# Batch 1's last three expert blocks moved from beside batch 3's second maxima to ahead of them, with filler products in their place

### Which function is being tuned?

```python
x = x + _L0_xattn_ref(_layernorm(x, axis=-1), ctx_1024, ctx_1024, mask_BxSxS2_bk1)
x = x + _L0_ffn_ref(_layernorm(x, axis=-1), L0_ffn_w1, L0_ffn_conv_w, L0_ffn_conv_b, L0_ffn_w2)
x = x + _L1_xattn_ref(_layernorm(x, axis=-1), ctx_1024, ctx_1024, L1_xattn_Wq, ...)
x = x + _L1_ffn_ref(_layernorm(x, axis=-1), L1_ffn_centroids, L1_ffn_Wp, L1_ffn_bp, L1_ffn_W1, ...)

# _L1_ffn_ref, its end
routing_logits = -dist / math.sqrt(CURVATURE)
top_v, top_i = jax.lax.top_k(routing_logits, TOP_K)
top_w = jax.nn.softmax(top_v, axis=-1)
comb = jnp.sum(jax.nn.one_hot(top_i, E, dtype=x.dtype) * top_w[..., None], axis=2)
h = jax.nn.gelu(jnp.einsum('bnd,edf->bnef', x, W1) + b1, approximate=False)
y = jnp.einsum('bnef,efd->bned', h, W2) + b2
out = jnp.einsum('bne,bned->bnd', comb, y)
```

### What was edited?

Batch 1's 45 steps now all stand ahead of period 3's maxima: 11 instead of 9 after the second query, 17 instead of 10 after the query's transposes, and none in the maxima. These blocks use PSUM banks 0 and 1 for themselves and bank 2 for their outputs, as all blocks numbered below EARLY do, so the scores of the maxima wait for the Gelu and the copy of all of them. Beside the maxima of period 3 TensorE gets two products of 128x512 that nothing reads after each of the first 11 steps (periods 0 and 1 have them already, period 2 has none). The wait for sort 2's BASE_STEP moves to batch 2's first block, and the store of batch 0 stands behind all four stores of batch 1's slots in SyncE's program.

```diff
-EARLY = 12
-SLOT_WORK = [slot_steps(0, SLOT_TILES), slot_steps(0, EARLY) + slot_steps(EARLY, SLOT_TILES), slot_steps(0, SLOT_TILES)]
+EARLY = SLOT_TILES
+SLOT_WORK = [slot_steps(0, SLOT_TILES), slot_steps(0, SLOT_TILES), slot_steps(0, SLOT_TILES)]
...
     1: [((3, "conv_2"), 1), ((3, "conv_3"), 2), ((3, "hidden_1"), 2), ((3, "hidden_3"), 2), ((3, "norm2"), 8),
-        ((3, "query"), 2), ((3, "query1"), 9), ((3, "key_features"), 10)]
-       + [((3, f"max_{n}"), 1) for n in range(9)] + [((3, "shift"), 45)],
+        ((3, "query"), 2), ((3, "query1"), 11), ((3, "key_features"), 17)],
...
             load_slots(1)
-            for n in range(EARLY // LOAD_TILES):
+            for n in range(-(-EARLY // LOAD_TILES)):
                 store_slots(1, n)
             store(0)
-            for n in range(EARLY // LOAD_TILES, LOADS):
+            for n in range(-(-EARLY // LOAD_TILES), LOADS):
                 store_slots(1, n)
...
-                        if (m, k) in ((0, 1), (1, EARLY)):
-                            wait(pe, sort, m + 1, BASE_STEP)
+                        if (m, k) == (0, 1):
+                            wait(pe, sort, 1, BASE_STEP)
+                        elif (m, k) == (2, 0):
+                            wait(pe, sort, 2, BASE_STEP)
...
                         wait(pe, slot_g, 1, EARLY)
-                        wait(pe, slot_out, 1, EARLY // LOAD_TILES)
+                        wait(pe, slot_out, 1, -(-EARLY // LOAD_TILES))
                     for n in range(3 * TILES):
                         token_scores(b, 1, n)
...
-                        if p < 2 and n < 3 * TILES - 1:
+                        if p != DENSE - 1 and n < 3 * TILES - 1:
 
                             keep_busy(2, 6)
```

### Where does the old version spend its time?

The page is one execution under the profiler, slowest core; times in us unless marked ns, Lnnn a source line. Parts: engine busy times, 40 slices in busy tenths (PEclk is TensorE's granted clock), DMA queues, the critical chain, the costliest instruction groups (busy, mean ns, idle before and its releaser), DMA issues.

```text
span 497.6 us, 10566 instructions
## 1 busy us (share of the span) xinstructions
PE 457.8 (92%) x3770; PEld 257.7 (52%) x3770; DVE 349.7 (70%) x1117; ACT 284.5 (57%) x500; POOL 109.2 (22%) x147
## 2 busy tenths in 40 slices
PE   5999998999999999979899999999988889898995
PEld 1324433342445343234535888247976239795775
DVE  6889778699589779868877536136778244734786
ACT  2366537635844771862577445846456775448762
POOL 4710301040310104055100600082106410006110
PEclk9999999999999999999999999999999999899999
DMA  7793100000100000003000111210002410011000
GB/s 203 183 315 101 39 1 3 0 22 0 41 1 0 1 3 21 1 11 108 5 1 1 46 43 39 79 33 13 22 29 80 123 39 22 10 37 47 13 21 23
DMA packets 31978, 22.19 MB, mean 45 GB/s; under 512 B 5672, under 2 KB 28472, under 8 KB 31928
## 3 DMA queue, kind: packets, MB, share of 16 engines
q1 hardware_dynamic: 29528, 17.90, 12.5%
q0 software_dynamic: 1536, 3.15, 2.1%
q10 hardware_dynamic: 864, 0.47, 0.4%
HBM read 13.98 MB, written 7.54 MB: 43 GB/s over the span
## 4 chain that ended last, share of the span: by engine, by line
PE 61%; DVE 23%; ACT 12%; issue 2%; POOL 1%; DMA 1%; ACTq 0%; DVEq 0%; POOLq 0%
PE ps L1974 9%; DVE q_feat L1591 9%; PE ps L2035 5%; PE ps L2043 4%; ACT probs L956 4%; PE ps L2021 3%; PE ps L1808 3%; PE ps L2018 3%; PE ps L2074 2%; PE ps L2057 2%; PE ps L1962 2%; PE ps L1961 2%; DVE top L1643 2%; PE ps L1964 2%; PE ps L1963 2%
## 5 line engine op out<-in xcount | busy, mean ns | idle before, releaser
L1591 DVE TENSOR_REDUCE q_feat<-ps 128x6 f16<-128x924 f32 (+1 forms) x96 | 93.2, 1015 | 30.6 <-PE ps L2074 19.8
L956 ACT ACTIVATE probs<-ps 128x1024 f32<-128x1024 f32 x80 | 79.9, 1029 | 21.0 <-PE ps L2021 11.9
L1808 PE MATMUL ps<-ones,ident 128*128 128x512 f16 x171 | 48.5, 396 | 6.7 <-DVE minus_round L1187 4.7
L1974 PE MATMUL ps<-ew,hidden 128*128 x360 | 51.0, 287 | 1.0 <-ACT hidden L890 1.0
L1974 PEld LDWEIGHTS ps<-ew,hidden 128*128 128x128 f32 x360 | 44.4, 194 | 3.0 <-issue 2.0
L1961 PE MATMUL ps<-tile_hot,eb_rows 128*128 128x128 f16 x180 | 39.7, 221 | 3.2 <-ACT slot_t L871 3.1
L871 ACT ACTIVATE slot_t<-ps 128x256 f16<-128x256 f16 x45 | 17.2, 383 | 41.0 <-PE ps L1948 41.0
L1962 PE MATMUL ps<-slot_t,ew_hi 128*128 128x128 f16 x180 | 39.9, 222 | 0.2
L946 ACT ACTIVATE q_op<-ps 128x512 f16<-128x512 f16 x32 | 19.0, 594 | 36.1 <-PE ps L2095 36.1
L1963 PE MATMUL ps<-slot_t,ew_hi 128*128 128x128 f16 x180 | 39.6, 220 | 0.0
L1964 PE MATMUL ps<-slot_t,ew_lo 128*128 128x128 f16 x180 | 39.5, 219 | 0.0
(11 more groups left out here) (334 smaller groups left out, 1009.7 us busy)
## 6 DMA issues: line engine op xcount, KB each, us to landing
slot_rows<-slots_in SPq DMA_DIRECT2D x9, 256.0 KB, 3.3
slots_out<-hidden SPq DMA_DIRECT2D x9, 256.0 KB, 2.3
hidden<-moe_w_dram SPq DMA_DIRECT2D x1, 2048.0 KB, 9.9
slots_in<-slot_rows SPq DMA_DIRECT2D x2, 960.0 KB, 7.0
out_dram<-y_sum SPq DMA_DIRECT2D x4, 256.0 KB, 2.7
x_in<-x_dram SPq DMA_DIRECT2D x3, 256.0 KB, 2.9
slot_rows<-slots_in SPq DMA_DIRECT2D x3, 192.0 KB, 3.9
slots_out<-hidden SPq DMA_DIRECT2D x3, 192.0 KB, 2.1
```

The lines of the kernel that those rows point to most:

```text
L956: nc.scalar.activation(probs[:, slot:slot + 2, :], bank(2 * (k % 2), 2).rearrange("p (c t) -> p c t", c=2), ACT.Exp).then_inc(exped[l].sem, 1)
L1591: nc.vector.tensor_reduce(shift[:, :, h0:h0 + n], scores.rearrange("p s (h k) -> p s h k", k=KEYS), AX_X, ALU.max, negate=True).then_inc(m ...
L1808: nc.tensor.matmul(bank(i), ident16[:], ones16[:].unsqueeze(1).broadcast_to([P, TILES, P]), start=True, stop=True)
L1974: mm = nc.tensor.matmul(slot_out_bank(m, k)[:, at:at + D], slot_hidden[:, k % 2, c], ew2_flat[:, c * D:][:, bass.ds(first_of[m, k], D)], s ...
```

### How long did it take before?

| | us |
|---|---|
| time, median of 3 runs (lowest, highest) | 505.11 (504.26, 506.3) |
| the profiled execution, own time | 499.34 |
| its span | 497.6 |
| TensorE busy | 457.8 (92%) |
| VectorE busy | 349.7 (70%) |
| ScalarE busy | 284.5 (57%) |
| GpSimd busy | 109.2 (22%) |

### What happened to the run time?

Slower: a run takes 1.5% more time than it did.

| | before | changed |
|---|---|---|
| time, median of 4 runs (lowest, highest), us | 504.69 (502.94, 506.3) | 511.02 (510.1, 511.86) |
| the profiled execution, own time, us | 499.34 | 511.86 |
| its span, us | 497.6 | 510.1 |
| its mean granted clock | 0.997 | 0.980 |

The ratio of the two kernels over their runs is 1.0147, with a 95% interval of 1.0107 to 1.0187: 7.4 us slower (5.4 to 9.4). The medians in the table lie 6.3 us apart, which is inside that interval. A second set of runs of the same two kernels gave 1.0117 (1.0072 to 1.0162), 5.9 us. Ratios leave out runs in the slow state, among them one of the kernel before that took 1087.2 us. The two profiled executions lie 12.5 us apart, which is more than the change costs: 2.8 us of it arose before period 3 and 2.1 us after it, where each trace has dips of the clock in places of its own.

What follows compares the result with a forecast made beforehand. TensorE was taken to set the pace up to the ranks, VectorE afterwards. Blocks +5.9 us less 1.7 us of waits gave +4.2 us, 505.1 to 509.3; predicted 509.2 us, range 506.6 to 511.4.

Steps and rivals of the forecast that it cites:

- The path: Where the change acts, TensorE sets the pace up to the ranks and VectorE afterwards, in the second maxima.
- the maxima's term: In period 3's second maxima, VectorE's waits for scores shrink once the blocks are gone: 1.7 us back.
- TensorE is the late engine ahead of the ranks, and each moved block adds its full time: Ahead of the ranks VectorE stood idle 2.0 us for TensorE, so each moved block adds 1.96 us to the chain.
- The block's price, 3 x 1.96 = 5.9 us: Blocks 12 to 14 put ahead of the ranks, at the 1.96 us between neighbouring down products: +5.9 us.
- Some of the 1.0 us that TensorE had free might be filled: In the 14.1 us before the ranks TensorE has 1.0 us free, behind a ScalarE copy; little of it filled.
- The maxima give back 1.7 of 1.9 us: In the second maxima VectorE waits 1.9 us in five pieces for scores; at most that returns, say 1.7 us.
- The filler should cost nothing, as no row shows a lowered clock there: The 22 filler products beside 1 us reductions in the maxima should cost nothing and give nothing.
- The earlier gather of batch 1 ends no wait of the chain: Batch 1's earlier gather ends no wait of the chain; no time was counted for it.
- The strongest way to no loss: clock lost near the maxima that fillers give back: Near the maxima, 3 us of clock regained meet 3.0 us of cost; time stays 505 us (same 0.10, faster 0.04).

### Why the prediction had the sign right and the size too small

The prediction added 5.9 us for the three blocks ahead of the ranks and took off 1.7 us for the maxima, +4.2 us in all. In the traces the same two terms are +6.8 and +0.8 us. The path was right; the maxima's term had the wrong sign.

The main cause of the slower time: on TensorE the three blocks now stand ahead of the rank products that VectorE's sort waits for, and VectorE's wait for them grew from 2.0 to 8.8 us. With the same work, but the rank products moved ahead of the three blocks' last nine steps, the kernel took 504.25 us, 1.0007 times the kernel before (0.9974 to 1.0039), where the changed kernel took 1.0147 and 1.0117 times that in two sets of runs. In the traces the stretch from the choices to batch 2's blocks grew by 7.6 us: 6.8 us ahead of the sort and 0.8 us in the maxima. With the rank products moved up it is 2.0 us longer than before, and the runs of that kernel had a somewhat higher mean clock (0.989 to 0.997, against a median of 0.986), so that the time flatters it a little.

- **TensorE is the late engine ahead of the ranks, and each moved block adds its full time.** Right. With three quarters of the products of the three blocks left out, VectorE's wait for the ranks fell from 8.8 to 6.5 us and the time from 511.0 to 508.0 us (509.9 in the second set).
- **The block's price, 3 x 1.96 = 5.9 us.** Too low by 0.9 us. It was read from the distance of two down products in the undisturbed run of blocks. Over the whole way to the ranks the three blocks added 6.50 us of busy time (2.17 us each) and 0.27 us of idle time. Why a block costs 2.17 us near the query's transposes and 1.96 us elsewhere was not isolated.
- **Some of the 1.0 us that TensorE had free might be filled.** It wasn't: TensorE waited 1.0 us for a copy by ScalarE on this way before, and 1.2 us for another one after the change.
- **The maxima give back 1.7 of 1.9 us.** This is the step that failed, with the wrong sign: they took 15.00 us instead of 14.17. The reasoning was that VectorE would be alone in setting the pace once the blocks were gone. That holds at full clock: ahead of the third score step TensorE sat idle for 2.67 us, and with this gap filled by 12 more fillers the maxima took 12.10 us, with VectorE busy 12.00 of them. The give-back was thus 2.1 us, and the fall of the clock, with the fillers that ran at half clock, took 2.9.
- **The filler should cost nothing, as no row shows a lowered clock there.** The rows of the kernel before showed the clock of a stretch that the blocks kept busy. They did not say what the clock would do once the blocks were gone. This is where the step broke. TensorE's first two score steps and their fillers ended at 383.7 us, the next scores needed VectorE's first reduction, and that stood behind 3.9 us of sort. TensorE idled 2.67 us and worked at half clock for about 6.8 us, in which a pair of fillers takes 1.03 us and the eight bias products 2.07 us. With no fillers in this period, a gap of 3.7 us and the clock at half, the maxima took 12.95 us. By that the fillers, priced at nothing, cost about 2.05 us of the 2.9 and the clock by itself about 0.85, an estimate. The gap could be estimated ahead of the change: behind the ranks come 3.9 us of sort, which the trace of before shows, and about 1 us of first reduction, less what TensorE has left to do, 2.6 us in the changed kernel.
- **The fillers' other side.** With no filler in this period the maxima were shorter even at half clock, but the clock stayed low for some 20 us and the stretch behind the maxima took 20.7 instead of 17.3 us; the time was 510.5 us, no better. Fillers only after the gap came too late to hold the clock, but the clock was up again sooner with them.
- **The earlier gather of batch 1 ends no wait of the chain.** Nothing speaks against it: the stretch from the maxima to batch 2's blocks is 17.3 us before and after.
- **The strongest way to no loss: clock lost near the maxima that fillers give back.** The 5.8 us between the timed runs and the profiled one of before go with the clock: over 27 runs of the kernel before the time goes from 499.1 us at a mean granted clock of 0.997 over about 503.2 at 0.986 to 506.5 at 0.979. That this loss lay beside the maxima is not borne out, though no run of before at a low mean clock has a trace. In seven traces, of before and of kernels close to the changed one, the clock fell in 10 of 21 cases behind three idle stretches of 2.2 to 2.3 us that all of them have outside these maxima; beside the maxima it fell only behind the new gap, and there in all four traces with it.

The Trainium skill, page "TensorE: Matmul & The Clock Gate", section "What's actually happening", says that the array's clock has two states, 1.2 and 2.4 GHz, that the low one is the default, and that activity releases it. These traces agree: the granted clock of the one-microsecond stretches is 1.00 or 0.50 save where it turns, it fell beside the maxima after TensorE had idled, and it returned sooner with the fillers (after some 6.8 us) than without (some 20 us).

### What carries over to other kernels?

Before work is moved on one engine, ask which other engine waits for the product behind it: three blocks cost about 2.1 us beside VectorE's reductions and 6.8 us ahead of the products that VectorE waited for; with the last nine of their steps right behind those products the stages took 2.0 us more than at the start, and the time no measurable amount. Work that leaves a stretch can leave its engine idle in it; look for that gap at the waits of the stretch's first steps. Here filler in the gap held the clock and filler after it did not, but even with the gap filled the kernel was slower than before (1.0072 times). Compare a kernel's timed runs with its profile's mean clock before pricing by one profile.

### What was not expected of the hardware?

- An idle stretch of 2.67 us on TensorE was followed by half clock beginning about 1 us after its end and lasting some 6.8 us, though TensorE was busy 0.91 to 1.00 of each of these microseconds. In a second trace of the same kernel 2.7 us of idle time ended at 386.3 us, and half clock lasted from 386.5 to 393.3 us.
- Idle stretches of 2.2 to 2.3 us in three other places were followed by half clock, for about 3.4 us, in 10 of 21 cases. Whether one was followed by it differed between traces of the same kernel.
- The mean granted clock differs between runs of one unchanged kernel (0.979 to 0.997 before), and the time goes with it, over 7.4 us, as much as the change costs.
